# Cross attention with every head on 32 array rows of its own, its parts laid out through DRAM

### What does this kernel compute?

```python
def _L0_xattn_ref(x, c, Wq, bq, Wk, bk, Wv, bv, Wo, bo):   # 8 heads of 8 channels
    q = split_heads(_proj(x, Wq, bq))
    k = split_heads(_proj(c, Wk, bk))
    v = split_heads(_proj(c, Wv, bv))
    q = _apply_rotary(q_emb, q)
    k = _apply_rotary(k_emb, k)
    scores = jnp.einsum('bhtc,bhsc->bhts', q, k) / math.sqrt(K_CH)
    p_attn = jax.nn.softmax(scores, axis=-1)
    out = jnp.einsum('bhts,bhsc->bhtc', p_attn, v)
    out = out.transpose(0, 1, 3, 2).reshape(b, N_HEADS * K_CH, t_t)
    return _proj(out, Wo, bo)
x = _layernorm(x + _L0_attn_ref(x, ...), axis=-1)
x = _layernorm(x + _L0_xattn_ref(x, ctx_2048, ...), axis=-1)
x = _layernorm(x + _L0_ffn_ref(x, ...), axis=-1)
```

### What does the change do?

- Every head now has 32 array rows of its own (`QK`): 31 rows hold the products of its parts and one the maxima, so that nothing is masked. Scores and transposed scores are matmuls on a row tile of 32 rows; the transposed scores become two matmuls of 256 columns instead of one of 512.
- The f16 parts are stored to DRAM and read back into this layout, five loads for each sequence of a tile, each to every fourth partition. The GpSimd masking goes; the copy to f16 moves from VectorE to GpSimd.
- Row maxima are written as f16, and the negation moves into ScalarE's copy; two turnings of maxima to a tile in place of four.
- The weighted sums of two heads share one column tile: both sums accumulate in one output of 32 partitions, so there are half as many outputs to copy and turn back (four transposes in place of eight, one reciprocal and one normalisation in place of two).
- The bias of the values is taken through the output projection once and added with the output's bias.
- The order is rewritten in 8 steps of two heads; the pipeline reaches one tile further on either side.

```diff
+    parts_dram = nc.dram_tensor("b_parts_dram", (2, P, 4 * T), F16, kind="Internal").ap()
...
-        dense = sb("dense", [P, 2, 2, 2, 2, T], F16)
-        qbd = sb("qbd", [P, 2, 2, 2, 4, T], F16)
-        vaug = sb("vaug", [P, 2, 2, 2, NHB, 32], F32)
+        QK = sb("QK", [P, 2, 4, 2, T], F16)
+        vaug = sb("vaug", [P, 2, 16, 2, 48], F32)
+        prob = sb("prob", [P, 2, NHB, 2, T], F32)
...
+            def store_parts(t):
...
+                sp.dma_start(parts_dram[t.k], parts[:, t.k, :, :].rearrange("p s t -> p (s t)")).then_inc(s_parts[t.k], 16)
+            def load_rows(t, b):
...
+                rows = parts_dram[t.k, b * CHB:(b + 1) * CHB, :].rearrange("(g p) s -> p g s", g=2)
+                sp.dma_start(QK[0:P:4, t.k, 2 * b:2 * b + 2, :, :].rearrange("p g i t -> p g (i t)"),
+                             rows[:, :, T:3 * T]).then_inc(s_dense[b][t.k], 16)
+                for r, i, slot in ((1, 0, 0), (1, 1, 2), (2, 0, 1), (2, 1, 3)):
+                    sp.dma_start(QK[r:P:4, t.k, 2 * b:2 * b + 2, i, :],
+                                 rows[:, :, slot * T:slot * T + T]).then_inc(s_dense[b][t.k], 16)
...
             def scores(t, b, h):
...
+                rows = slice(32 * hh, 32 * hh + 31)
                 for tt in range(2):
-                    mm = pe.matmul(psS[h % 2][:, tt, :], qbd[0:96, t.k, b, g, hh, tt * P:tt * P + P],
-                                   dense[0:96, t.k, b, g, 1, :], start=True, stop=True)
+                    mm = pe.matmul(psS[h % 2][:, tt, :], QK[rows, t.k, 2 * b + g, 0, tt * P:tt * P + P],
+                                   QK[rows, t.k, 2 * b + g, 1, :], start=(tt == 0), stop=(tt == 1), skip_group_check=True,
+                                   tile_position=(32 * hh, 0))
...
-                pe.matmul(psT[c % 2][:, :, :].rearrange("p a t -> p (a t)"), dense[0:97, t.k, b, g, 1, st * P:st * P + P],
-                          qbd[0:97, t.k, b, g, 2 * pr:2 * pr + 2, :].rearrange("p a t -> p (a t)"),
-                          start=True, stop=True).then_inc(s_ST, 1)
+                rows = slice(32 * hh, 32 * hh + 32)
+                for st in range(2):
+                    mm = pe.matmul(psT[h % 2][:, st, :], QK[rows, t.k, 2 * b + g, 1, st * P:st * P + P],
+                                   QK[rows, t.k, 2 * b + g, 0, :], start=(st == 0), stop=(st == 1), skip_group_check=True,
+                                   tile_position=(32 * hh, 0))
+                mm.then_inc(s_ST, 1)
...
+                for st in range(2):
+                    for hh in range(4):
+                        window = vaug[:, t.k, 8 * st + 4 * b + hh, :, :].rearrange("p g c -> p (g c)")[:, 32 * g:32 * g + 32]
+                        mm = pe.matmul(psO[b][32 * hh:32 * hh + 32, 0:T], window, prob[:, b, 4 * g + hh, st, :],
+                                       start=(g == 0 and st == 0), stop=(g == 1 and st == 1), skip_group_check=True,
+                                       tile_position=(0, 32 * hh))
...
+                for p in range(8):
+                    t, b, j = late_pair(it, p)
+                    for i in range(2):
+                        if it.there():
+                            scores(it, p // 4, 2 * (p % 4) + i)
+                        if t.there():
+                            scores_t(t, b, 2 * j + i)
+                    if p == 0 and pv.there():
+                        shift_turn(pv, 1)
+                    if p == 0 and it.at(2).there():
+                        project_qk(it.at(2))
+                    if p % 2 == 1 and pv.there():
+                        weighted(pv, p // 4, p // 2 % 2)
+                    if p == 2 and pv2.there():
+                        unorm_turn(pv2)
+                    if p == 4 and it.there():
+                        shift_turn(it, 0)
+                    if p == 4 and pv2.there():
+                        out_turn(pv2)
+                    if p == 4 and it.at(2).there():
                         project_swapped(it.at(2))
+                    if p == 6 and pv2.there():
+                        project_o(pv2)
+                    if p == 6 and it.at(1).there():
                         project_v(it.at(1))
...
-            def shifts(t, b, g):
-            def blocks(t, b):
...
+            nc.gpsimd.memset(QK[:], 0.0).then_inc(s_zero, 1)
+            nc.gpsimd.memset(vaug[:], 0.0).then_inc(s_vzero, 1)
```

More of the change, by code:

```diff
@@ L97, in place_constants @@
     W["mats"] = [sb(n, [P, P], F32) for n in ("wq", "wqs", "wk", "wks", "wv", "wo")]
-    for n in ("wq", "wqs", "wk", "wks", "wv", "wo"):
-        late += [(W[n][b * CHB:(b + 1) * CHB, b * CHB:(b + 1) * CHB], d[n]) for b in range(2)]
+    sb("bv", [P, 1], F32)
+    for b in range(2):
+        rows = slice(b * CHB, (b + 1) * CHB)
+        late += [(W[n][rows, rows], d[n]) for n in ("wq", "wqs", "wk", "wks")]
+        for g in range(2):
+            late.append((W["wv"][rows, rows].rearrange("c (hh g d) -> c g hh d", g=2, d=8)[:, g, :, :],
+                         d["wv"].rearrange("c (g hh d) -> c g hh d", g=2, d=8)[:, g, :, :]))
+            for hh in range(4):
+                to, of = b * CHB + 16 * hh + 8 * g, 32 * g + 8 * hh
+                late += [(W["wo"][to:to + 8, rows], d["wo"][of:of + 8, :]),
+                         (W["bv"][to:to + 8, :], d["bv"][:, of:of + 8].rearrange("o c -> c o"))]
     W["s_past"] = [ctx.enter_context(nc.semaphore("w_past_" + e)) for e in ("sp", "dve", "pool")]
@@ L794, in cross_attention @@
         psO = [psum(f"psO{i}", [P, 512], F32) for i in range(2)]
+        psO16 = [psO[i][:, T:T + P].bitcast(F16) for i in range(2)]
         psM = psum("psM", [P, 512], F32)
         psN = psum("psN", [P, 512], F32)
-        psN16 = psN[:, 0:64].bitcast(F16)
-        s_ones, s_zero, s_vones = sem("ones"), sem("zero"), sem("vones")
+        s_zero, s_vzero, s_vones, s_last, s_QK = sem("zero"), sem("vzero"), sem("vones"), sem("last"), sem("QK")
+        s_bv, s_bias = sem("bv"), sem("bias")
         s_past_sp, s_past_dve, s_past_pool = W["s_past"]
@@ L804, in cross_attention @@
         s_roped, s_hi, s_lo = sem("roped"), sem("hi"), sem("lo")
+        s_parts = pair("parts")
         s_dense = [pair(f"dense{b}_") for b in range(2)]
-        s_bd = sem("bd")
         s_v, s_vaug = sem("v"), sem("vaug")
         s_S, s_max = sem("S"), sem("max")
-        s_sh = sem("sh")
         s_mT, s_mTc = sem("mT"), sem("mTc")
-        s_shift = [[pair(f"shift{b}{g}_") for g in range(2)] for b in range(2)]
+        s_shift = [pair(f"shift{b}_") for b in range(2)]
         s_ST, s_exp, s_PV, s_U = sem("ST"), sem("exp"), sem("PV"), sem("U")
@@ L817, in cross_attention, with late_pair @@
         s_out = W["s_x2"]
-        def run(eng, body):
-            pipeline(eng, body, NT, ahead=2, behind=2)
-        nth = landed
+        LOADS = 5
+        def late_pair(it, p):
+            if p == 7:
+                return it, 0, 0
+            return (it.at(-1), 0, p + 1) if p < 3 else (it.at(-1), 1, p - 3)
         block = ctx.enter_context(nc.Block())
@@ L829, in _ @@
                 sp.wait_ge(W["s_x1"][k], rows_in)
-            def body(it):
-                t = it.at(2)
+            def store_parts(t):
+                sp.wait_ge(s_lo, t.n + 1)
+                sp.sem_inc(s_past_sp, 1)
+                if t.since(2):
+                    for b in range(2):
+                        m, v = landed(s_dense[b], t.at(-2), LOADS)
+                        sp.wait_ge(m, v)
+                        sp.sem_inc(s_past_sp, 1)
+                sp.dma_start(parts_dram[t.k], parts[:, t.k, :, :].rearrange("p s t -> p (s t)")).then_inc(s_parts[t.k], 16)
@@ new lines, in load_rows @@
+            def load_rows(t, b):
+                m, v = landed(s_parts, t)
+                sp.wait_ge(m, v)
+                sp.sem_inc(s_past_sp, 1)
+                if t.since(2):
+                    sp.wait_ge(s_ST, 16 * (t.n - 2) + 8 * b + 8)
+                    sp.sem_inc(s_past_sp, 1)
+                elif t.lo == 0 and b == 0:
+                    sp.wait_ge(s_QK, 1)
+                rows = parts_dram[t.k, b * CHB:(b + 1) * CHB, :].rearrange("(g p) s -> p g s", g=2)
[4 more added lines that the diff above has]
+                                 rows[:, :, slot * T:slot * T + T]).then_inc(s_dense[b][t.k], 16)
@@ new lines, in shift_rows @@
+            def shift_rows(t, b):
+                sp.wait_ge(s_mTc, 2 * t.n + b + 1)
+                sp.sem_inc(s_past_sp, 1)
+                for g in range(2):
+                    sp.dma_start(QK[31:P:32, t.k, 2 * b + g, 0, :], shiftT[4 * g:4 * g + 4, b, :]).then_inc(s_shift[b][t.k], 16)
+            def body(it):
+                if it.at(-1).there():
+                    shift_rows(it.at(-1), 1)
+                if it.at(1).there():
+                    store_parts(it.at(1))
+                t = it.at(3)
@@ L848, in dense_rows @@
[L848 to L862, removed]
@@ L882, in body @@
                 if it.there():
-                    shift_rows(it, 0, 1)
```

(173 more changed lines are left out.)

281 lines of the change are left out of this document (80 added, 201 removed).

### What does the profiler show before the change?

One profiled execution on the slowest core, in us unless ns is written; L12 is line 12 of the kernel. 1 busy time (PEld: TensorE's weight loads), 2 busy tenths in 40 slices (PEclk: granted clock), 3 DMA queues, 4 the chain that ended last, 5 costly groups with the idle time before them and its releaser, 6 DMA issues. The chain is left out here.

```text
span 1191.9 us, 28654 instructions
## 1 busy us (share of the span) xinstructions
PE 1064.8 (89%) x8018; PEld 594.3 (50%) x8018; DVE 935.3 (78%) x2146; ACT 640.5 (54%) x1405; POOL 663.8 (56%) x1223
## 2 busy tenths in 40 slices
PE   2988888874998999999999999999979999999984
PEld 1455444443444545544544544544435566566653
DVE  4888888973777877878878878878848889889882
ACT  1677777751666766766767767766741122212211
POOL 2777777746665676676666666666201342432342
PEclk9999999986999999999999999999989999999998
DMA  2111111211223121111121121111130011011101
GB/s 71 40 58 53 53 53 53 62 55 38 82 74 93 52 55 49 51 56 48 52 56 47 52 56 48 51 53 43 33 98 18 18 36 54 18 54 54 36 18 35
DMA packets 78916, 60.27 MB, mean 51 GB/s; under 512 B 14736, under 2 KB 77584, under 8 KB 78864
## 3 DMA queue, kind: packets, MB, share of 16 engines
q1 hardware_dynamic: 78864, 59.63, 17.2%
HBM read 34.15 MB, written 12.58 MB: 39 GB/s over the span
## 5 line engine op out<-in xcount | busy, mean ns | idle before, releaser
L1155 DVE TENSOR_REDUCE b_rowmax<-b_psS 128x2 f32<-128x512 f32 x512 | 340.4, 685 | 117.1 <-PE b_psS L915 115.0
L1087 ACT ACTIVATE b_prob<-b_psT 128x512 f32<-128x512 f32 x512 | 298.6, 598 | 93.2 <-PE b_psT L947 91.2
L1286 POOL TENSOR_SCALAR b_qbd<-b_dense,w_headmask 96x256 f16<-96x256 f16 x512 | 239.8, 487 | 107.6 <-DMA b_dense<-b_parts 107.6
L915 PE MATMUL b_psS<-b_dense,b_qbd 96*128 96x256 f16 x1024 | 200.3, 277 | 12.4 <-POOL b_qbd L1286 10.7
L947 PE MATMUL b_psT<-b_qbd,b_dense 97*128 97x512 f16 x512 | 195.4, 382 | 1.1 <-DMA b_qbd<-b_shiftT 1.1
L1641 POOL TENSOR_TENSOR c_h<-c_h,c_key 128x512 f32<-128x512 f32 x64 | 79.2, 1270 | 201.2 <-DVE c_key L1590 201.2
L961 PE MATMUL b_psO<-b_prob,b_vaug 128*32 128x256 f32 x2048 | 163.6, 391 | 0.2 <-ACT b_prob L1087 0.2
L1515 ACT ACTIVATE c_th<-c_psG 128x512 f32<-128x512 f32 x64 | 38.2, 597 | 206.4 <-PE c_psG L1458 206.4
L915 PEld LDWEIGHTS b_psS<-b_dense,b_qbd 96*128 96x128 f16 x1024 | 79.5, 98 | 106.2 <-issue 65.2
L1469 PE MATMUL c_psD<-w_wd,c_h 128*128 128x256 f32 x512 | 116.5, 387 | 9.0 <-POOL c_h L1641 9.0
L733 POOL TENSOR_SCALAR a_kbd<-a_qkT,a_headmask 128x256 f32<-128x256 f32 x256 | 116.9, 478 | 0.0
(11 more groups left out here) (144 smaller groups left out, 1808.8 us busy)
## 6 DMA issues: line engine op xcount, KB each, us to landing
b_dense<-b_parts SPq DMA_DIRECT2D x384, 32.0 KB, 1.9
a_xin<-in_x_dram SPq DMA_DIRECT2D x32, 128.0 KB, 2.1
a_xres<-in_x_dram SPq DMA_DIRECT2D x32, 128.0 KB, 2.0
x_dram<-w_a_xout SPq DMA_DIRECT2D x32, 128.0 KB, 1.9
w_b_xin<-x_dram SPq DMA_DIRECT2D x32, 128.0 KB, 2.1
w_b_cin<-in_ctx_dram SPq DMA_DIRECT2D x32, 128.0 KB, 2.1
b_xres<-x_dram SPq DMA_DIRECT2D x32, 128.0 KB, 2.0
x_dram<-w_b_xout SPq DMA_DIRECT2D x32, 128.0 KB, 1.9
```

What stands on the lines that cost most here:

```text
L915: mm = pe.matmul(psS[h % 2][:, tt, :], qbd[0:96, t.k, b, g, hh, tt * P:tt * P + P], dense[0:96, t.k, b, g, 1, :], start=True, stop=True)
L1087: act.activation(prob[:, c // 2, c % 2, :, :], psT[c % 2][:, :, :], ACT.Exp, scale=SCALE_B).then_inc(s_exp, 1)
L1155: nc.vector.tensor_reduce(rowmax[:, b, h // 4, h % 4, :], psS[h % 2][:, :, :], AX.X, ALU.max).then_inc(s_max, 1)
L1286: ins = nc.gpsimd.tensor_scalar(qbd[0:96, t.k, b, g, hh, :], dense[0:96, t.k, b, g, 0, :], W["headmask"][0:96, hh:hh + 1], 1.0, ALU.mult, ...
```

### How fast was the old version?

| what | value |
|---|---|
| time before, median of 3 runs | 1194.51 us (1194.27 to 1194.96) |
| profiled execution | span 1191.9 us |
| TensorE, whole span | 1064.8 us busy (89%) |
| VectorE, whole span | 935.3 us busy (78%) |
| ScalarE, whole span | 640.5 us busy (54%) |
| GpSimd, whole span | 663.8 us busy (56%) |
| 520 to 560 us, inside the cross attention | TensorE 38.47, VectorE 32.51, ScalarE 28.22, GpSimd 26.01 us busy, TensorE's granted clock 1.00 |
| row maxima in 500 to 620 us | 108 (16 to a tile) |

### What did the forecast say?

TensorE was taken to bound the cross attention: a tile falls from 17.8 to 14.5 us of its work, taken as 15.0 with uneven steps; 32 x 2.8 = 89 us less, about 5 us back at the ends, giving 1110 us, range 1078 to 1150.

### Did it help?

Run time went down by 6.4%.

The changed kernel took 1117.66 us, the median of four runs (1115.79 to 1119.87), against 1194.39 us before: a ratio of 0.9364 (95% interval 0.9349 to 0.9379). That is 76.7 us less; the forecast was 1110 us in a range of 1078 to 1150.

What follows compares the result with a forecast made beforehand.

Steps and rivals of the forecast that it cites:

- 14.5 us of TensorE's work: Cross attention: TensorE's own sum for a tile after the change, down from 17.8 us.
- 0.5 us on top: Cross attention: uneven steps of TensorE and VectorE with two score buffers, taking a tile from 14.5 to 15.0 us.
- minus 1.6 us a tile: TensorE: 0.6 us from fewer switches to column tiles, 0.4 from halved turnings of sums, perhaps 0.6 from fewer maxima waits.
- 0.6 us for switches to column tiles: TensorE's weighted sums: fewer switches to column tiles save 0.6 us a tile.
- minus 2.6 us a tile: Scores and transposed scores: row tiles overlap, so a step of 0.88 us counts as about 0.55.
- 0.55 in place of 0.88: Scores and transposed scores of four heads: us of TensorE for a step, with partial overlap of row tiles.
- 0.9 us a tile given back to switches between whole-array and row-tile matmuls: TensorE in cross attention: more such switches take back about 0.9 us of a tile's saving.
- The strongest rival: Array: no row-tile overlap, every tiling change drains it; 18.3 us a tile, 1216 us; chance of any slower result 0.07.
- VectorE nearly level at 12.5 us: Cross attention: VectorE falls from 14.5 to about 12.5 us a tile, of which 10.9 are the maxima.
- The clock, which the forecast took as full: TensorE in cross attention: priced at full clock, with no term for a fall.
- About 5 us more at the ends: Ends of the cross attention: zeroing wider tiles, the DRAM trip and one more pipeline step cost about 5 us.

### Why was the prediction right, and which of its steps were not?

The measured 1117.66 us lie inside the forecast range of 1078 to 1150 us, 8 us above the forecast of 1110 us. The mechanism was right: TensorE bounded the cross attention, and a shorter TensorE program shortened it. But several terms of the sum were mis-sized and their errors partly cancelled, so the small miss is in part luck. For a tile (two of the 64 sequences, 32 tiles in all) the forecast had 14.5 us of TensorE's work and 0.5 us on top, for uneven steps of TensorE and VectorE. In two tiles at full clock the work was 13.63 and 13.15 us, with about 1.0 us of idle time; falls of TensorE's clock, which had no term in the sum, brought the mean tile back to 15.0 us by starts, the number of the forecast.

**The main cause.** Most of the gain is the shorter, freer order of TensorE's work, not the overlap of row tiles. With scores taken over all 128 rows, so that no two of their matmuls overlap and everything else stays, the kernel took 1139.75 us, at a full clock: 54.6 of the 76.7 us, 71%, remain. (The share is counted by taking the overlap away from the whole change; the overlap alone in the kernel before was not run.) There TensorE idled 0.05 of 40 us; before, 0.73 of 17.90 us in a tile, and it had 17.17 us of work in that tile against 15.8 us. Two parts of this were shown in the kernel before. Issuing the weighted sums in pairs, four stretches on column tiles in a tile in place of eight, took about 0.9 us off TensorE's work but gave only 1191.6 us, since TensorE then waited longer for the negated maxima. With VectorE's negations of the maxima also out of the way the kernel took 1167.4 us. TensorE's work was 16.3 and 16.2 us a tile in these two kernels and its idle time 1.3 and 0.5 us, so the second edit freed idle time: the work saved by pairing counted once the chain from maximum over negation to turning (the transpose of the maxima) was shorter. What the negations alone would give was not run. The other half of the 54.6 us, from 1167.4 to 1139.75 us, was not divided by runs; halved turnings of maxima and sums, the masking that went and the new places of the steps are in it.

**The forecast minus 1.6 us a tile for fewer switches to column tiles, fewer turnings and fewer waits for the maxima.** Too small: without overlap a tile went from 17.95 to 15.8 us, 2.15 us less. The separate 0.6 us for switches to column tiles was 0.9 us of work.

**The forecast minus 2.6 us a tile for overlapping row tiles.** The scores and transposed scores of four heads, where nothing interrupts them, took 0.37 us by starts up to the weighted sums, against 0.97 us in the run over all 128 rows; the forecast was 0.55 in place of 0.88. Not every step runs unbroken: over a tile TensorE's busy time fell from 15.8 us without overlap to 13.63 and 13.15 us, 2.2 to 2.6 us less, with the switches to row tiles already paid. As time the overlap gave less: 1.3 us a tile at full clock (15.8 to 14.47 us with idle time filled), 22.1 us in the changed kernel and 34.3 us where filling kept the clock full (1139.75 to 1105.45 us). The forecast, less its 0.9 us for switches and its 0.5 us for uneven steps, had 1.2 us: the net was near, its parts were not. The rest turned into idle time of TensorE, some 8 us in 120 us: 3.0 us in waits for the row maxima, 2.7 us for VectorE's rotated products and 1.5 us for the maxima on their way through DMA. The Trainium skill, page "TensorEngine Tiling (Array Packing)", section Key Properties, says that different tiles can execute weight loads and matmuls in parallel; the eight starts within 0.17 us agree.

**The forecast 0.9 us a tile given back to switches between whole-array and row-tile matmuls.** No run here isolates it, but starts at full clock give an estimate. In the changed kernel the last whole-array products before a step of scores held 0.53 us (571.17 to 571.70 us) and the first ones after such a step 0.54 us (573.80 to 574.34); with scores over all 128 rows the same products held 0.43 us each (611.73 to 612.16 and 615.02 to 615.45). About six such changes a tile at 0.1 us are 0.6 us, so 0.9 was somewhat too large. The strongest rival, that row tiles don't overlap and every switch costs, forecast 18.3 us a tile and 1216 us. Its first condition fell with the 0.37 us step. Run deliberately without overlap, the kernel was still at 1139.75 us when all rows worked, but at 1574.8 us when one group of 32 rows did all the work: the price of a loss of overlap was misjudged both ways.

**VectorE nearly level at 12.5 us.** Right: 12.73 us of a tile of 14.14 us. With the maxima over half of the keys the kernel took 1087.61 us; part of these 30 us is the clock, and against the kernel with idle time filled, at an equal clock, a tile lost 0.6 us.

**The clock, which the forecast took as full.** It wasn't: the granted clock was 0.96 over 520 to 560 us, and a tile with a fall in it took 15.7 us in place of 14.1 or 14.7. With eight extra matmuls in TensorE's idle time it stayed at 1.00 and the time was 1105.45 us, so the falls cost at least 12.2 us. A tile of 15.0 us was the forecast number, but is 14.47 us with these falls on top. With twice the work behind the sums (transposes, copies, reciprocals, normalisations) the kernel took 1118.22 us, no more than the change: its tiles held 14.8 us, but its clock stayed at 1.00 in the same window. TensorE idled there as much as in the changed kernel, 2.78 and 2.84 of 40 us, so what exactly makes the clock fall stays open.

**About 5 us more at the ends.** Much too small. In the profiles the mean of 21 tiles in the middle fell from 17.96 to 15.0 us by the starts of the sums with the input (one to a tile), which for 32 tiles is 95 us; the forecast had 89, since it took the tile before as 17.8 us. But the first matmul of the feed-forward part came only 75.1 us earlier (802.20 in place of 877.29 us), so by this estimate about 20 us went back outside the steady tiles: 3.5 us in a later end of the self attention, for which no run shows a reason, and some 16 us at the ends. The first sum with the input came 21.9 us later than before (346.62 in place of 324.75 us). No run divides these 16 us. The larger saving in the tiles offset a part of them, and what is left is about the miss of 8 us.

### What carries over to other kernels?

Before pricing a new use of the array, add up what the engine's order itself costs: stretches on another tiling that could be joined, and small operations of another engine between a result and the matmul that needs it. Saved matmul time counts only as far as the next wait on the path; here one edit gave about 4 us alone and 27 us together with the one that freed its wait. Once TensorE is no longer the only limit, look at the granted clock tile by tile: work put into an idle stretch made the kernel faster.

### What did the runs show of the hardware that was not expected?

- TensorE busy 40.00 of 40 us had a granted clock of 0.50, lasting through the stage, when its scores ran one after another on one group of 32 rows; in the same order over all 128 rows the clock was 1.00. The Trainium skill, page "TensorE: Matmul & The Clock Gate", section What's actually happening, says that the clock is set by how busy the engine has been. By the profile's busy share the two runs hardly differ (40.00 and 39.95 of 40 us), so that share alone doesn't tell which level is granted; the measurement decides.
- In the changed kernel the granted clock fell after a stretch of 2 us in which TensorE was busy 1.48 us, but held at 1.00 one tile earlier after one of 1.15 us; 0.46 us of filling work a tile (562.57 to 563.03 us by starts) kept it at 1.00 from 480 to 720 us.
- Eight f16 matmuls of 256 columns on four row tiles started within 0.17 us, and the next work started 0.37 us after the first.
